# First MLP weights loaded past the attention's buffers, and residual steps, transposes and a GELU copy moved, in a transformer block on one core

## The diff under test

Five things are changed, all between the last attention steps and the first MLP units.

- The first piece of `ffn_w1` is loaded into `w1_first`, which lies over `W[:, MK, HI]`, once `K` of the last head is done; the first piece of `ffn_w2` into `w2_first`, over the buffer `QK`, once all scores are done. Before, both went through `raw`. `x_back` of batch 2 is loaded between them, where it waited for the end of both splits before.
- `res` of batch 2 stands behind the last `V` tiles (before: behind `Z` of unit 0), that of batch 3 behind the last `Y` tile and the first two `Z` tiles of unit 1 (before: one behind each of the last `Y` tiles). `hat1` of batch 1 moves from the last `V` tiles to the `Y` tiles ahead of them, that of batch 2 from `H` of unit 1 to `Z` of unit 0.
- The four transposes of batches 1, 2 and 3 are cut in two pairs with other work between the pairs, and those of batch 2 stand among the last `Y` tiles.
- GpSimd's list is put in another order.
- GELU's high part is copied by ScalarE, by VectorE before.

```diff
-    steps += hh(0, 0, 2) + d(NH - 3) + hh(0, 2, 4) + d(NH - 2) + x(1, 1) + z(0, 0, 2) + d(NH - 1) + z(0, 2, 4)
-    steps += hh(1) + [("Y", G - 1, B - 1, i) for i in range(TT)] + x(1, 2)
-    steps += z(1, 0, 2) + hh(2) + z(1, 2, 4) + x(1, 3) + z(2) + hh(3)
+    y3 = [("Y", G - 1, B - 1, i) for i in range(TT)]
+    steps += hh(0, 0, 2) + d(NH - 3) + hh(0, 2, 4) + x(1, 1, 0, 2) + d(NH - 2) + x(1, 1, 2, 4)
+    steps += z(0, 0, 2) + d(NH - 1) + z(0, 2, 4) + hh(1)
+    steps += y3[:2] + x(1, 2, 0, 2) + y3[2:3] + x(1, 2, 2, 4) + y3[3:]
+    steps += z(1, 0, 2) + hh(2) + z(1, 2, 3) + x(1, 3, 0, 2) + z(1, 3, 4) + x(1, 3, 2, 4) + z(2) + hh(3)
...
-RES_AT = [clump_tiles(NH - 9)[0], clump_tiles(NH - 5)[0], [("Z", 0, i) for i in range(TT)],
-          [("Y", G - 1, B - 1, i) for i in range(TT)]]
-HAT1_AT = [[("O", NH - 10)] * 2 + [("O", NH - 9)] * 2, [("V", G - 1, B - 1, i) for i in range(TT)],
-           [("H", 1, i) for i in range(TT)], [("H", 2, i) for i in range(TT)]]
+RES_AT = [clump_tiles(NH - 9)[0], clump_tiles(NH - 5)[0], clump_tiles(NH - 1)[1],
+          [("Y", G - 1, B - 1, TT - 1)] * 2 + [("Z", 1, 0), ("Z", 1, 1)]]
+HAT1_AT = [[("O", NH - 10)] * 2 + [("O", NH - 9)] * 2, clump_tiles(NH - 1)[0],
+           [("Z", 0, i) for i in range(TT)], [("H", 2, i) for i in range(TT)]]
...
+                if n == NH - 1:
+                    sp.wait_ge(m_done, AT[("K", n)] + 1)
+                    sp.dma_start(w1_first[:, :, :], w1_v[0]).then_inc(mlp_loaded[0], 16)
                     sp.wait_ge(xx_stored, 32)
-                    load_raw(w1_v[0], R_MLP)
-                if n == NH - 1:
-                    load_raw(w2_v[0], R_MLP + 1)
+                    load_x_back(2)
+                    sp.wait_ge(s_done, TT * NH)
+                    sp.dma_start(w2_first[:, :, :], w2_v[0]).then_inc(mlp_loaded[1], 16)
...
-            sp.wait_ge(raw_free, R_MLP + 2)
-            load_x_back(2)
...
-                    split_pieces(MQ, FFN_AT[0][0], R_MLP)
-            for n in range(NH - LAG + 1, NH):
-                for j in range(TT):
-                    low_part(n, j)
-                if n == NH - 3:
-                    used("V", G - 1, B - 1, TT - 1)
-                if n < NH - 1:
-                    split_pieces(MO, FFN_AT[0][1], R_MLP + 1, range(2 * (n - NH + 3), 2 * (n - NH + 4)))
-            for b in (2, 3):
-                inverse_std(2 * B + b)
-                add_xx(b)
+                    split_pieces(MQ, FFN_AT[0][0], R_MLP, src=w1_first)
+            add_xx(2, range(2))
+
+            def w2_pieces(*pieces):
+                split_pieces(MO, FFN_AT[0][1], R_MLP + 1, pieces, src=w2_first)
+
+            used("V", G - 1, B - 1, TT - 1)
+            w2_pieces(0, 1)
+            for j in range(TT):
+                low_part(NH - 3, j)
+            w2_pieces(2)
+            for j in range(TT):
+                low_part(NH - 2, j)
+            inverse_std(2 * B + 2)
+            add_xx(2, range(2, TT))
+            w2_pieces(3)
+            for j in range(TT):
+                low_part(NH - 1, j)
+            add_xx(3, range(TT - 1))
+            inverse_std(2 * B + 3)
+            add_xx(3, range(TT - 1, TT))
...
+                    if j == 0 and n == 0:
+                        act.wait_ge(w_ready[FFN_AT[0][0]], 4 * G + 4)
+                    if j == 0 and n > 2:
+                        act.wait_ge(m_done, AT[("Z", n - 2, TT - 1)] + 1)
+                    act.wait_ge(gelu_done, at + 1)
+                    nc.scalar.copy(hid(n)[:, HI, j, :], x4[:, j, :]).then_inc(h_hi, 1)
...
-                    dve.wait_ge(gelu_done, at + 1)
-                    v.tensor_copy(hid(n)[:, HI, j, :], x4[:, j, :]).then_inc(h_hi, 1)
```

More of the change, by code:

```diff
@@ L190, in build @@
         row_sum = sb("row_sum", [P, TT])
-        W = sb("W", [P, 4, 2, 4, 512], F32R)
+        heads_w = ExitStack()
+        W = sb("W", [P, 4, 2, 4, 512], F32R, stack=heads_w)
+        heads_w.close()
+        sb("w1_first_below", [P, MK, 2, 4, 512])
+        w1_first = sb("w1_first", [P, 4, 512])
+        sb("w1_first_above", [P, 2 * (4 - MK) - 1, 4, 512])
         raw = sb("raw", [P, 4, 512])
@@ L236, in build @@
         xx_in = sb("xx_in", [P, 2, TT, D])
-        QK = sb("QK", [P, 2, 2, S], F32R)
+        scores_in = ExitStack()
+        QK = sb("QK", [P, 2, 2, S], F32R, stack=scores_in)
+        scores_in.close()
+        w2_first = sb("w2_first", [P, 4, 512])
         hid0 = W[:, MK]
@@ L344, in build @@
         h_done = sem("h_done")
+        mlp_loaded = [sem(f"mlp_loaded{n}") for n in range(2)]
         gelu_done = sem("gelu_done")
@@ L645, in split_pieces @@
                 for q in pieces:
-                    if q == 0:
-                        pool.wait_ge(raw_loaded, 16 * (r + 1))
+                    if q == 0 and r in (R_MLP, R_MLP + 1):
+                        pool.wait_ge(mlp_loaded[r - R_MLP], 16)
+                    elif q == 0:
+                        pool.wait_ge(raw_loaded, 16 * (r + 1 if r < R_MLP else r - 1))
                     split(mat, dst, q, r, scale, src)
```

## The program it belongs to

```
x1 = _ln(x) * (1.0 + scale1) + shift1
qkv = (x1 @ qkv_w + qkv_b)                       # 16 heads of 128
attn = softmax(q k^T * scale)
attn_out = (attn v) @ out_w + out_b
x = x + gate1 * attn_out
x2 = _ln(x) * (1.0 + scale2) + shift2
h = gelu(x2 @ ffn_w1 + ffn_b1)                   # 512 -> 2048
x = x + gate2 * (h @ ffn_w2 + ffn_b2)            # 2048 -> 512
```

## Where the time went without the edit

| | |
|---|---|
| median of 3 runs | 1535.91 us (1533.69 to 1536.06) |
| profiled execution | 1537.82 us |
| its span | 1536.1 us |
| TensorE busy | 1474.4 us, 96% |
| VectorE busy | 895.2 us, 58% |
| ScalarE busy | 566.7 us, 37% |
| GpSimd busy | 775.3 us, 50% |
| mean granted clock of TensorE | 0.987 |

### Its profile

The page is one execution under the profiler, slowest core; times in us unless marked ns, Lnnn a source line. Parts: engine busy times, 40 slices in busy tenths (PEclk is TensorE's granted clock), DMA queues, the critical chain, the costliest instruction groups (busy, mean ns, idle before and its releaser), DMA issues.

```text
span 1536.1 us, 17897 instructions
## 1 busy us (share of the span) xinstructions
PE 1474.4 (96%) x6414; PEld 1189.9 (77%) x6414; DVE 895.2 (58%) x1573; ACT 566.7 (37%) x1166; POOL 775.3 (50%) x803
## 2 busy tenths in 40 slices
PE   4798999999999999999999999999999899999998
PEld 2286777778888888888888888888887788888886
DVE  5668869654564745546455464678666634333356
ACT  1035445454353533536344362533643221111110
POOL 2846848277573638739255783754765305122000
PEclk9899999999999999999999999999999899999999
DMA  9456866775754655756374484847576475333343
GB/s 323 141 146 188 256 162 168 206 233 178 205 165 137 193 159 169 233 164 207 98 219 155 153 266 138 240 131 212 156 251 175 164 249 204 110 107 112 110 131 103
DMA packets 217992, 273.31 MB, mean 178 GB/s; under 512 B 12320, under 2 KB 143456, under 8 KB 214824
## 3 DMA queue, kind: packets, MB, share of 16 engines
q1 hardware_dynamic: 181040, 205.05, 45.0%
q10 hardware_dynamic: 36864, 67.13, 13.4%
HBM read 175.60 MB, written 96.53 MB: 177 GB/s over the span
## 4 chain that ended last, share of the span: by engine, by line
PE 80%; DVE 10%; ACT 3%; DMA 2%; POOL 2%; ACTq 1%; issue 1%; SPq 1%; DVEq 0%; POOLq 0%
PE ps_m L1169 59%; PE ps_s L1169 19%; ACT prob L853 2%; DVE stats L943 1%; DVE prob L1058 1%; DVE acc L970 1%; DVE raw L891 1%; ACTq L810 1%; DMA probT<-p_mid 1%; DVE raw L967 1%; PE ps_m L1177 1%; POOL probT L708 1%; DVE QK L1007 1%; DMA p_mid<-prob 1%; DMA raw<-x_mid 1%
## 5 line engine op out<-in xcount | busy, mean ns | idle before, releaser
L708 POOL TENSOR_TENSOR probT<-probT 128x512 fp32r<-128x512 f32 x256 | 326.7, 1312 | 320.9 <-ACT probT L862 320.2
L1169 PE MATMUL ps_m<-xT,W 128*128 128x512 f32 x1536 | 360.1, 390 | 0.3 <-DVE xT L1005 0.3
L1169 PEld LDWEIGHTS ps_m<-xT,W 128*128 128x128 f32 x1536 | 288.6, 188 | 61.3 <-DVE xT L1005 1.4
L702 POOL TENSOR_SCALAR prob<-prob,row_inv 128x512 f32<-128x512 f32 x256 | 175.7, 708 | 58.6 <-DVE row_inv L1053 58.0
L853 ACT ACTIVATE prob<-ps_s,neg_max 128x512 f32<-128x512 f32 x256 | 172.8, 689 | 81.9 <-DVE neg_max L1048 58.9
L1169 PE MATMUL ps_s<-QK 128*128 128x512 f32 x768 | 188.2, 393 | 6.9 <-DVE QK L1007 6.9
L1169 PE MATMUL ps_m<-probT,V 128*128 128x512 f32 x768 | 185.3, 390 | 0.7 <-POOL probT L708 0.7
L1169 PE MATMUL ps_m<-W,O 128*128 128x512 f32 x768 | 179.7, 393 | 5.0 <-DVE V L1005 5.0
L802 ACT ACTIVATE QK<-ps_m,cols 128x512 fp32r<-128x512 f32 x128 | 87.6, 695 | 258.3 <-PE ps_m L1169 258.1
L1007 DVE SCALAR_TENSOR_TENSOR QK<-ps_m,cols,QK 128x512 fp32r<-128x512 f32 x128 | 95.5, 746 | 146.2 <-ACT QK L802 146.1
L1169 PE MATMUL ps_m<-W,xT 128*128 128x512 f32 x768 | 177.1, 389 | 0.0
(11 more groups left out here) (135 smaller groups left out, 1337.9 us busy)
## 6 DMA issues: line engine op xcount, KB each, us to landing
p_mid<-prob SPq DMA_DIRECT2D x256, 256.0 KB, 5.5
probT<-p_mid ACTq DMA_DIRECT2D x256, 256.0 KB, 4.3
xT<-xT_mid SPq DMA_DIRECT2D x96, 512.0 KB, 6.5
xT_mid<-xT SPq DMA_DIRECT2D x8, 2048.0 KB, 7.5
raw<-in_L_cond_qkv_w SPq DMA_DIRECT2D x12, 1024.0 KB, 6.3
raw<-in_L_cond_ffn_w SPq DMA_DIRECT2D x8, 1024.0 KB, 9.0
acc<-in_x SPq DMA_DIRECT2D x4, 1024.0 KB, 8.2
ada_raw<-in_L_cond_ada_w SPq DMA_DIRECT2D x4, 1024.0 KB, 11.3
```

What stands on the lines that cost most here:

```text
L702: nc.gpsimd.tensor_scalar(prob_tile(n, t), prob_tile(n, t), row_inv[:, t:t + 1], 1.0, ALU.mult, ALU.mult).then_inc(norm_done, 1)
L708: nc.gpsimd.tensor_tensor(low, f(low), f(probT[:, HI, j, :]), ALU.subtract).then_inc(c_lo, 1)
L1169: last = mm(out_ap, stationary(a, k), moving(c, k), start=(k == 0 and n == 0), stop=(k == last_k - 1 and n == len(PAIRS) - 1))
```

## On the chip

Run time went up by 0.77%.

The changed kernel takes 1545.44 us (median of 5, 1544.16 to 1549.01), the kernel before 1534.66 us beside it (median of 5). The ratio is 1.0077, 95% interval 1.0063 to 1.0090: 0.8% slower. The profiled execution of the changed kernel took 1549.01 us, its span is 1547.3 us, 11.2 us longer than the span before.

What follows compares the result with a forecast made beforehand. TensorE, busy for 96% of the span, was taken to set the time. Sum: 1535.9 us, minus 9 won in the passage, plus 5.2 lost to D of head 63, gives 1532 us; range 1526 to 1539.

Steps and rivals of the forecast that it cites:

- A loss of 5 to 6 us to D of head 63: At the last V tiles: batch 2's residual steps and late load delay V's low parts, so D of head 63 comes later.
- part of the delay as absorbed by stalls that go: Stalls at D of heads 61 and 62 and at batch 1's transposes go, absorbing part of some 7 us of waiting.
- The strongest way to the other side: x_back lands only at 1142 us, V parts hold TensorE 12 us, its clock falls: 1540 us; chance of slower 0.23.
- 9 us back behind the last Y tiles: Nearly all of 8.2 us of waits and half-clock matmuls, plus about 1 us of shorter waits, would be won back.
- Batch 3's 0.88 us back: At batch 3's transposes: their 0.88 us cost, counted within the 8.2 us, would nearly all be won back.
- GpSimd's list: add_xx and half of w2's split ahead of the low parts hold Z of unit 0 a little more.
- GELU's copy: On ScalarE it is off the path: an H tile takes TensorE 2.7 us, its unit is needed a unit later.

## Afterwards

### Why the prediction was wrong

I forecast 1532 us and faster; the kernel takes 1545.44 us and is 0.8% slower. (D of a head is TensorE's product of its probabilities with V; H and Z are the two matmuls of an MLP unit, Y the output projection. The passage is the stretch from D of head 60 to H of unit 3.)

**The main cause.** Batch 2's four residual steps stand one behind each of the last V tiles in VectorE's list, so V's low parts, which the next attention product needs, wait for them, and they wait for a load. TensorE stood still for 12.8 us in that product. With batch 2's step alone put back at its old place (residual step and normalising on VectorE, and GpSimd's share of it, all else as changed) the kernel took 1531.39 us, 14 us less than 1545.44 and a little less than the kernel before (ratio 0.9984, 0.9973 to 0.9994). In the trace the passage became 16.7 us shorter.

**"A loss of 5 to 6 us to D of head 63": the step that failed.** The mechanism was named, and its size was 15.95 us. I had put the last of V's low parts at 1148 us; it was ready at 1155.5. Two things made that. The load landed at about 1142.6 us where I had put 1137: it was issued from 1130.1 to 1132.8, as forecast, but the slowest part took 10.3 us, and with the load issued some 9 us sooner it took no less (10.6). And VectorE's own steps were sized at 2.4 us each from a stretch in which GpSimd stood still; the three that counted took 3.2, 2.4 and 3.5 us, the last of them (1151.29 to 1154.83) beside GpSimd's split of a weight. On top of the waits, the matmuls between them ran slower, 1.65 us for three where three took 0.84, and held D of head 60 for some 3 us more. Last, I counted part of the delay as absorbed by stalls that go. Those stalls came to 3.6 us before (0.7 at D of head 62, 1.4 and 1.5 at batch 1's transposes and behind them; D of head 61 had none). They did go, but a wait of 3.31 us for the last piece of w2 and a lower clock behind the hold (24 matmuls in 7.00 us for 5.6) came in their place. With 3 MB of other transfers issued later, the wait for the load fell from 9.99 to 2.14 us, and the time only from 1545.44 to 1539.91 us. So the late load is at least 5.5 us of the loss; in that run GpSimd's split also came sooner and slowed the residual steps. The rest is work on the wrong side of the low parts, VectorE's and GpSimd's, which no run separates.

**The strongest way to the other side** was this one, the load at 1142 us, a hold of 12 us (measured: 12.8 us of waits) and a clock that falls behind it. Its price of 1540 us was 5 us short: it leaves about 1 us for the clock, where slower matmuls cost some 3 us within D of head 60 and 1.4 us behind it, and it has neither the wait for w2 nor the one at batch 3's transposes.

**"9 us back behind the last Y tiles": right in size, wrong in its cause.** Between D of head 63 and H of unit 2 the changed kernel wins 8.9 us, where 7.3 of my 8.2 us of waits and slow matmuls stood. I gave the credit to the residual steps placed elsewhere together with the pairs. With both residual steps and GpSimd's order back at their old places and the pairs, the new loads, batch 1's earlier normalising and the GELU copy kept, the kernel took 1526.35 us, ratio 0.9946. With the transposes in fours on top it took 1535.66 us, no different from before, with waits of 0.77 and 2.31 us and slow matmuls behind them (24 in 8.42 us). That stretch took 46.11 us before, 43.40 with the fours, 37.93 with the pairs and 37.18 in the changed kernel. So the pairs are 5.5 us of the 8.9, the loads, normalising and copy together 2.7, and the place of batch 3's residual step only some 0.7.

**"Batch 3's 0.88 us back": missed in sign.** The pairs alone did bring it back: without the new place of batch 3's residual step its transposes had no wait. That place cost instead. Its moments (mean and variance) are ready at 1230.8 us, its four normalising steps then run at 1.5 us each beside GpSimd's split, and the transposes wait 3.47 us. Putting that step back took the time from 1531.58 to 1526.35 us.

**GpSimd's list** with w2's split ahead of the low parts was to hold TensorE a little more. With batch 2's residual step already back, putting the old order back moved the time by 0.2 us (1531.39 to 1531.58), which is nothing. **GELU's copy** was called off the path, and it is: 1527.69 and 1526.35 us with the copy on the one engine and the other. **The loads past raw** were not run by themselves; they and the GELU copy and batch 1's earlier normalising together left the kernel at a ratio of 1.000 (0.999 to 1.001). In the traces that nothing is two things: 2.7 us won between D of head 63 and H of unit 2, and 1.6 us lost ahead of it, between D of heads 60 and 63. Why those are lost stays open.

By passages the parts are as follows, each the difference of two traces: loads, copy and normalising 107.36 - 108.52 = -1.2 us; pairs 99.50 - 107.36 = -7.9; batch 3's residual step 103.88 - 99.50 = +4.4; GpSimd's order 103.20 - 103.88 = -0.7; batch 2's residual step 119.94 - 103.20 = +16.7. Their sum is +11.4 us by the unrounded lengths, as it must be for one chain of kernels, and the spans differ by 11.2. Each trace is one execution, so a part of 1 us or less says little, and each part holds for the place in the chain at which it was taken.

### What to carry to other kernels

In an engine's in-order list, ask of each step put in: what does it wait for, and who waits for the steps behind it. A step that waits for a load must not stand ahead of one that feeds the bottleneck engine, and the slack has to hold the step's duration beside a busy neighbour, not the one from a quiet stretch. Where TensorE waits for its output banks to be drained, putting two transposes among other tiles in place of four in a row won 8 us of 1535 here without moving any work between engines. When a change has several parts, one of which costs, its parts taken back one by one show which are worth keeping: here a 0.8% loss held a 0.5% gain.

### What the runs showed of the hardware

Some steps of VectorE slow beside GpSimd. The normalising step (L1019) in the timeline of the changed kernel, first for batch 1 with GpSimd idle, then for batch 3 beside the split of a weight:

```profile
1128.59 0.54 DVE L1019 TENSOR_SCALAR acc<-acc,mean_var,rstd 128x512 f32<-128x512 f32 x1
...
1235.03 1.51 DVE L1019 TENSOR_SCALAR acc<-acc,mean_var,rstd 128x512 f32<-128x512 f32 x1
```

GpSimd's own rows of the same stretch:

```profile
1234.65 1.60 POOL L652 TENSOR_TENSOR W<-raw,W 128x512 fp32r<-128x512 f32 x1
1236.23 0.79 POOL L650 TENSOR_SCALAR W<-raw 128x512 fp32r<-128x512 f32 x1
```

With GpSimd idle the step took 0.54 us; beside the split it took 1.5, and GpSimd's own subtraction 1.6 for 1.3. The addition in the residual step (L1011), with two operands in SBUF, went from 0.69 to 1.66 us in the same way. The step for the moments (L973), with one, took 0.69 us in both cases. The Trainium skill, "SBUF — State Buffer", section "SBUF: two separate sides", says that VectorE and GpSimd share one pair of ports which is "an exclusive lock, not a bandwidth split". The trace fits this: the step that starts at 1235.03 us took 0.97 us longer than the 0.54 alone, and it overlaps a GpSimd instruction that ends at 1236.25. The trace shows the delay, not the lock itself.

SP's issues took longer with more transfers queued ahead. The four stores of head 62, 256 KB each, took 12.15 us to issue in the changed kernel, behind 3 MB of other transfers, and 3.67 us in the kernel in which those 3 MB were issued later. Everything behind them in SP's list waited with them: batch 2's x_back was issued from 1130.1 us in the one kernel and from 1120.7 in the other. From issue to landing its slowest part took about as long in both, 10.3 and 10.6 us.
